# A graph layer's edge, attention and node stages, put into turns of two pairs with one wait each

**Profiler page.** One profiled execution on the slowest core, in us unless ns is written; L12 is line 12 of the kernel. 1 busy time (PEld: TensorE's weight loads), 2 busy tenths in 40 slices (PEclk: granted clock), 3 DMA queues, 4 the chain that ended last, 5 costly groups with the idle time before them and its releaser, 6 DMA issues.

```text
span 1769.5 us, 20646 instructions
## 1 busy us (share of the span) xinstructions
PE 1404.3 (79%) x7218; PEld 1015.6 (57%) x7218; DVE 971.7 (55%) x1890; ACT 764.0 (43%) x1617; POOL 1043.9 (59%) x1032
## 2 busy tenths in 40 slices
PE   5768788788788788787788787878888877978887
PEld 3435556556565556555565565656665655656666
DVE  4877775555545555545555444545455544545553
ACT  0223334445444444444444443445454444534442
POOL 6666666556565666665556665556665556655630
PEclk7889999899898899898889998989998989888999
DMA  8555554344443444443344443334444334433421
GB/s 318 193 203 188 171 165 124 110 126 125 125 139 112 118 129 123 126 141 108 108 117 137 128 126 112 114 114 131 135 127 123 113 115 132 120 118 110 118 83 36
DMA packets 107338, 232.77 MB, mean 132 GB/s; under 512 B 21729, under 2 KB 46561, under 8 KB 105185
## 3 DMA queue, kind: packets, MB, share of 16 engines
q0 software_dynamic: 49152, 134.28, 26.5%
q1 hardware_dynamic: 56640, 93.87, 16.3%
q10 hardware_dynamic: 1440, 3.29, 0.5%
HBM read 206.19 MB, written 25.17 MB: 131 GB/s over the span
## 4 chain that ended last, share of the span: by engine, by line
PE 43%; another core or an unknown queue 18%; DVE 16%; ACT 12%; issue 9%; DVEq 1%; DMA 0%; POOL 0%; ACTq 0%
PE both L666 16%; PE bank L696 11%; PE bank L706 9%; ACT msg L317 6%; DVE msg L514 4%; PE bank L666 4%; DVE mx L562 3%; DVE dif L566 3%; DVE onehot L528 3%; ACT bank L313 2%; PE bank L777 1%; ACT h L326 1%; PE both L830 1%; DVE aggT L551 1%
## 5 line engine op out<-in xcount | busy, mean ns | idle before, releaser
L287 POOL DMA_INDIRECT xg<-xb_dram,srcs x864 | 873.5, 1011 | 575.3 <-ACT bank L313 331.6
L514 DVE SCALAR_TENSOR_TENSOR msg<-bank,msg 128x512 fp32r<-128x512 f32 x512 | 347.8, 688 | 614.8 <-ACT msg L317 366.8
L317 ACT ACTIVATE msg<-bank 128x512 fp32r<-128x512 f32 x512 | 296.0, 598 | 823.2 <-remote 444.2
L706 PE MATMUL bank<-msg,onehot 128*128 128x512 f32 x1024 | 409.0, 482 | 188.6 <-DVE msg L514 126.3
L706 PEld LDWEIGHTS bank<-msg,onehot 128*128 128x128 f32 x1024 | 171.1, 202 | 326.4 <-issue 165.4
L696 PE MATMUL bank<-we,ea 64*128 64x256 f32 x2048 | 307.6, 421 | 4.2 <-DVE bank L423 2.3
L313 ACT COPY bank<-xg 128x512 f32<-128x512 f32 x432 | 258.4, 598 | 58.0 <-DVE msg L514 33.3
L696 PEld LDWEIGHTS bank<-we,ea 64*128 64x128 f32 x2048 | 187.1, 197 | 111.5 <-issue 80.0
L666 PE MATMUL both<-iwT,xT 128*128 128x256 f32 x256 | 106.4, 559 | 148.9 <-DVE dif L566 144.1
L287 POOL DMA_INDIRECT xg<-in_x_dram,srcs x160 | 169.5, 1059 | 87.4 <-issue 48.4
L666 PEld LDWEIGHTS both<-iwT,xT 128*128 128x128 f32 x256 | 69.4, 284 | 177.5 <-DVE dif L566 157.6
(11 more groups left out here) (105 smaller groups left out, 1334.4 us busy)
## 6 DMA issues: line engine op xcount, KB each, us to landing
ea<-in_ea_dram SPq DMA_DIRECT2D x128, 256.0 KB
xg<-xb_dram,srcs POOLq DMA_INDIRECT x864
xT<-in_xT_dram SPq DMA_DIRECT2D x32, 256.0 KB
aggT<-in_xT_dram SPq DMA_DIRECT2D x32, 256.0 KB
xrow<-in_x_dram SPq DMA_DIRECT2D x8, 1024.0 KB
xb_dram<-xrow SPq DMA_DIRECT2D x8, 1024.0 KB
oT_dram<-oT SPq DMA_DIRECT2D x32, 256.0 KB
xn<-in_x_dram SPq DMA_DIRECT2D x32, 256.0 KB
```

The lines of the kernel that those rows point to most:

```text
L287: pool.indirect_dma_start(xg[:, q % NX, n * C:(n + 1) * C], None, t["x"] if q < XB_PAIR else k.xb_dram[:, :], bass.IndirectOffsetOnAxis(k. ...
L317: nc.scalar.activation(msg[:, q % 4, 0, :], EA[q % 3][:, :], ACT.Relu).then_inc(s_mh, 1)
L514: nc.vector.scalar_tensor_tensor(msg[:, q % 4, 1, :], EA[q % 3][:, :], 0.0, msg[:, q % 4, 0, :].bitcast(fp32), ALU.max, ALU.subtract).then ...
L706: ins = nc.tensor.matmul(G[n % 2][:, :], onehot[:, n % 2, 2 * j + two, :], msg[:, q % 4, :, two * C:(two + 1) * C], start=j == 0 and two == 0,
```

**Starting point.**

| | before |
|---|---|
| time, median of 3 runs (lowest to highest) | 1783.68 us (1782.05 to 1798.61) |
| profiled execution: time, span | 1771.31 us, 1769.5 us |
| PE busy | 1404.3 us, 79% |
| PE weight loads busy | 1015.6 us, 57% |
| VectorE (DVE) busy | 971.7 us, 55% |
| ScalarE (ACT) busy | 764.0 us, 43% |
| GpSimd (POOL) busy | 1043.9 us, 59% |
| granted PE clock, mean | 0.905 of full speed |

**Computes.**

```python
ea  = edge_attr @ w_e + b_e
msg = relu(x[src] + ea)
agg = segment_sum(msg, dst, num_segments=N)
t   = x + agg
h_local = bn1(relu(t @ w1 + b1) @ w2 + b2 + x)
q, k, v = split(x.reshape(256, 32, 256) @ in_w.T + in_b)      # 4 heads of 64
attn    = softmax(q @ k.T / 8)                                # in groups of 32 nodes
h_attn  = bn2((attn @ v) @ out_w.T + out_b + x)
out = h_local + h_attn
out = bn3(out + relu(out @ m_w1 + m_b1) @ m_w2 + m_b2)
return layernorm(x + out)
```

**Modification.** A turn now holds two pairs, and a block of nodes eight turns. On PE a turn begins with the products of two pairs, whose wait for `s_seed` is the only one in most turns; then come the sums of the two pairs of the turn before, without a wait of their own. The seed of the odd pair now waits for one low more than before. Attention takes steps 3 to 12, of a range of two blocks' turns, the node stage 13 turns. Most waits of PE for other engines are left to the last blocks only. The high and low halves of a message have tensors of their own, and each is summed by a matmul of 256 columns into the same 256 columns; the join on VectorE is gone. The other 256 columns of the group's banks hold the iota and half of the edge bias, which VectorE now reads there.

```diff
-NODE_STEPS = 20
-LAST_START = 4 * (NG - 1) + 11
-NODE_START = [PI * (j + 2) for j in range(IT - 1)] + [LAST_START]
-SLOTS = LAST_START + NODE_STEPS
+NODE_TURNS = 13
+LAST_START = ND + 6
+NODE_START = [TI * (j + 2) + 1 for j in range(IT - 1)] + [LAST_START]
+TURNS = LAST_START + NODE_TURNS
...
+def heads_in(turn):
+
+    return [(i, turn - TI * i) for i in range(IT) if 0 <= turn - TI * i < 2 * TI]
...
             def seed(q):
                 act.wait_ge(s_xg[q % NX], 32 * (q // NX + 1))
-                act.wait_ge(s_ml, q - 2)
+
+                act.wait_ge(s_ml, q - 2 if q % 2 == 0 else q - 1)
                 nc.scalar.copy(EA[q % 3][:, :], xg[:, q % NX, :]).then_inc(s_seed, 1)
...
+            def early_attention(i, step):
+                if step == 5:
+                    if i == 0:
+                        act.wait_ge(s_vec, 16)
+                    biased(k.kT, X[0], vecT[:, V_INB + 2:V_INB + 4], ACT.Identity)
+                    biased(k.qT, X[2], vecT[:, V_INB:V_INB + 2], ACT.Identity)
+                if step == 10:
+                    if i == IT - 1:
+                        act.wait_ge(s_v, i + 1)
...
+            def early(turn):
+                if turn % 2 == 0 and 2 <= turn <= 2 * NG:
+                    copy_agg(turn // 2 - 1)
+                for i, step in heads_in(turn):
+                    early_attention(i, step)
+                for j, step in nodes_in(turn):
+                    early_node(j, step)
+
+            for turn in range(TURNS):
+                a, b = 2 * turn, 2 * turn + 1
+                if XB_PAIR <= a + 2 < NP:
+                    seed(a + 2)
+                if a < NP:
+                    high(a)
+                if a + 2 < XB_PAIR:
+                    early(turn)
+                if b < NP:
+                    high(b)
+                if a + 2 >= XB_PAIR:
+                    early(turn)
+                if XB_PAIR <= b + 2 < NP:
+                    seed(b + 2)
+                n = turn // 2 + 1
+                if turn % 2 == 0 and 2 <= n < NG:
+                    act.wait_ge(s_ea[n % NEA], 16 * (n // NEA + 1))
+                for i, step in heads_in(turn):
+                    late_attention(i, step)
+                for j, step in nodes_in(turn):
+                    late_node(j, step)
...
             def make_onehot(n):
                 nc.vector.tensor_tensor(
                     onehot[:, n % 2, :, :],
-                    k.iota[:, :].unsqueeze(1).to_broadcast([P, TG, P]),
+                    G[n % 2][:, 2 * P:3 * P].unsqueeze(1).to_broadcast([P, TG, P]),
                     k.rel[:, n, :].unsqueeze(2).to_broadcast([P, TG, P]),
-                    ALU.is_equal).then_inc(s_hot, 1)
-
-            def join_agg(n):
-                dve.wait_ge(s_high, n + 1)
-                nc.vector.tensor_tensor(k.agg[:, :], G[n % 2][:, C:2 * C], k.agg[:, :], ALU.add
-                                        ).then_inc(s_agg, 1)
+                    ALU.is_equal)
...
             def sum_pair(q):
                 n, j = q // PG, q % PG
-                pe.wait_ge(s_ml, q + 1)
+                if q >= NP - 2:
+                    pe.wait_ge(s_ml, q + 1)
                 for two in range(2):
-                    ins = nc.tensor.matmul(G[n % 2][:, :], onehot[:, n % 2, 2 * j + two, :],
-                                           msg[:, q % 4, :, two * C:(two + 1) * C],
-                                           start=j == 0 and two == 0,
-                                           stop=j == PG - 1 and two == 1)
+                    for half in (mh, ml):
+                        ins = nc.tensor.matmul(G[n % 2][:, 0:C], onehot[:, n % 2, 2 * j + two, :],
+                                               half[:, q % 4, two * C:(two + 1) * C],
+                                               start=j == 0 and two == 0 and half is mh,
+                                               stop=j == PG - 1 and two == 1 and half is ml)
                 ins.then_inc(s_seg, 1)
...
+                if step in (8, 9):
+                    b = step - 8
+                    if i == IT - 1 and b == 0:
+                        pe.wait_ge(s_dif, i + 1)
...
+            for turn in range(TURNS):
+                if turn < ND:
+                    products(turn)
+                if 1 <= turn <= ND:
+                    sum_pair(2 * turn - 2)
+                    sum_pair(2 * turn - 1)
+                if turn % 2 == 1 and 3 <= turn <= 2 * NG + 1:
+                    transpose_agg(turn // 2 - 1)
+                if turn < TI:
+                    weights(turn)
+                for i, step in heads_in(turn):
+                    attention(i, step)
+                for j, step in nodes_in(turn):
+                    node(j, step)
```

More of the change, by code:

```diff
@@ L218, in _ @@
                 load_part(m)
[L219 to L224, removed]
+            for turn in range(TURNS):
+                i, p = turn // TI, turn % TI
+                if turn % 2 == 1 and turn // 2 + 2 < NG:
+                    load_ea(turn // 2 + 2)
+                m = turn // 4
+                if turn % 4 == 3 and m < XB:
                     sp.wait_ge(s_xadd, 2 * m + 2)
@@ L227, in _ @@
                                  ).then_inc(s_xbst[m % 2], 16)
-                if slot % (2 * PG) == 2 and 2 <= m + 1 < XB:
+                if turn % 4 == 1 and 2 <= m + 1 < XB:
                     load_part(m + 1)
[L230 to L234, removed]
+                if p == 3 and i + AHEAD < IT:
                     preload(i + AHEAD)
-                if p == 12 and i + 1 < IT:
+                if p == 5 and i + 1 < IT:
                     load_xT(i + 1)
-                for j, step in nodes_in(slot):
-                    if step == 5:
+                for h, step in heads_in(turn):
+                    if step == 12:
+                        sp.wait_ge(s_oc, h + 1)
+                        sp.dma_start(k.oT_dram[h, :, :, :], k.oT[:, h % 2, :, :]
+                                     ).then_inc(s_ost[h % 2], 16)
+                for j, step in nodes_in(turn):
+                    if step == 4:
                         if j == 0:
@@ L430, in _ @@
             dve.wait_ge(s_ident, 4)
+            for n in range(2):
+                ins = nc.vector.tensor_copy(G[n][:, 2 * P:3 * P], k.iota[:, :])
+            step_of(ins)
             nc.vector.memset(k.eps[:, :], LN_EPS)
@@ L433, in _ @@
             dve.wait_ge(s_ber, 16)
+            for n in range(2):
+                ins = nc.vector.tensor_copy(G[n][:, 3 * P:4 * P], k.be_rows[:, n * P:(n + 1) * P])
+            step_of(ins)
             seed(0)
@@ L462, in _, with weights @@
             nc.vector.tensor_copy(k.bad_i[:, :], span)
-            def weights(slot):
-                if slot == 3:
+            def weights(turn):
+                if turn == 1:
                     dve.wait_ge(s_gam, 16)
@@ L480, in weights @@
                     step_of(ins)
-                if slot == 4:
+                if turn == 2:
                     settle()
@@ L506, in weights @@
                                             ALU.add)
-                if slot == 6:
+                if turn == 3:
                     dve.wait_ge(s_mc, 1)
@@ L632, in node @@
                     ins.then_inc(s_y, 1)
[L634 to L656, removed]
+            add_be(0)
+            make_onehot(0)
+            for turn in range(TURNS):
+                a, b = 2 * turn, 2 * turn + 1
+                if a + 2 < XB_PAIR:
+                    seed(a + 2)
+                if a < NP:
+                    low(a)
+                if b < NP:
+                    low(b)
+                if b + 2 < XB_PAIR:
+                    seed(b + 2)
+                n = turn // 2
+                if turn % 2 == 1:
+                    if 1 <= n <= NG:
+                        add_agg(n - 1)
+                    if n + 1 < 2 * XB:
+                        add_be(n + 1)
+                    if n + 1 < NG:
+                        make_onehot(n + 1)
+                if turn < TI:
+                    weights(turn)
+                for i, step in heads_in(turn):
+                    attention(i, step)
+                for j, step in nodes_in(turn):
                     node(j, step)
@@ L685, in products @@
                 n, h = d // 2, d % 2
-                if h == 0:
-                    pe.wait_ge(s_ea[n % NEA], 16 * (n // NEA + 1))
+                if h == 0 and n < 2:
+                    pe.wait_ge(s_ea[n], 16)
                 if 2 * d < XB_PAIR:
@@ L795, in node @@
                     ins.then_inc(s_p1, 1)
[L796 to L798 removed]
+                if step == 4:
+                    if j >= IT - 2:
                         pe.wait_ge(s_h1, j + 1)
[L800 to L807 removed]
@@ L808, in node @@
-                if step in (7, 9):
-                    half = step // 2 - 3
-                    if half == 0 and j >= IT - 2:
+                        pe.wait_ge(s_oc, IT)
+                    for b in range(CC):
+                        to = B[:, b * NB:(b + 1) * NB]
```

(56 more changed lines are left out.)

198 lines of the change are left out of this document (82 added, 116 removed).

**Forecast.** PE was taken to set the pace: 1404 us of work, 75 of weight loads, about 170 of idle time and 12 from profiled execution to median gave about 1660 us, range 1570 to 1750.

**Outcome.** Run time went up by 0.67%.

The kernel after takes 1790.47 us (median of 42 runs, 1775.89 to 1802.18) where the kernel before, run beside it, takes 1783.16 us (1763.07 to 1803.38, 42 runs). The ratio is 1.0067, 95% interval 1.0047 to 1.0088: 0.7% slower, where 7% faster was predicted. A ratio in this document compares, of each kernel, only the faster runs (those within 1.5% of its fastest), so that it differs a little from the quotient of the medians, which is 1.0041 here.

The account below looks back on a forecast made before the run.

Parts of the forecast that it names:

- the two waits: PE's steady waits before the change: value products for shifted scores, 77.4 us; pair sums for messages' low halves, 57.9 us.
- The change takes both waits out of the steady loop: Scores run two turns ahead of the value products; sums use messages that the turn's single wait already vouches for.
- The loop of a turn takes 4.6 to 5.0 us: Loop from products through highs, low and seed to next products: 4.6 to 5.0 us, against about 5.2 of PE work.
- The terms that are named: Two products 1.14 us, two highs 0.60 each, last low 0.69, seed 0.60, ScalarE's early work on average 0.75 a turn.
- About 170 us of idle time left: PE's remaining idle time: 60 us at start and end, 50 in score turns, 60 in light turns.
- 75 us for the weight loads of the halves: Sums need 1024 more matmuls, each with up to 0.15 us of weight load, of which half was counted.
- The iota's new place counts as nothing: Moving the iota that VectorE reads was counted as costing no time.
- The other side: PE can't run ahead, ScalarE or VectorE delays paid in full: 6.7 us a turn, 1840 us; slower by over 1%: 0.12.
- the 12 by which the median was to lie above the span: Allowance of 12 us in the forecast sum, since the median time lies above the profiled execution.

**Why the prediction was wrong.**

The change puts PE's work into turns with one wait each; 1660 us was predicted, from 1784, and 1790 measured: no gain, and 0.4% (by the medians) to 0.7% (by the ratio) slower.

**The main cause.** Most of PE's idle time in this kernel does not come from the order of its work but from late reports: while the indirect gathers move data, the semaphore by which PE tells that a matmul is in PSUM comes up to 5.5 us after the matmul's recorded end (in the kernel before up to 9.1 us). The whole change therefore moved the idle time and did not remove it: PE waited 169.9 us in 900 us of steady running before, at two places, and 170.5 us after, nearly all at one. With most of the gathers left out no report was late, PE was busy 96 to 97% of the steady stretch, its idle time over the whole run was 129 us in place of 371, and the turns took 1432 us, the old order 1440. So with prompt reports the whole change is worth 0.6%; most of what the two waits cost, which the prediction wanted to save, was not the order's.

The Trainium skill, page "SBUF — State Buffer", section "Who interferes with whom", says that "DMA never contends with a compute engine". The section is about ports of SBUF. Taken as a rule for the time of this kernel it does not hold: PE is busy 729.6 of 900 us with the gathers (81%) and 580.7 of 600 without (97%), and the measurement decides. By which path the gathers delay the reports, SBUF's ports or another, no run here shows.

**Step by step.**

- *"The change takes both waits out of the steady loop."* By name it does: neither is among PE's waits after the change. By time it doesn't, because both were in the main symptoms. In the kernel before, the scores ended at 1003.43 us by the record and were reported at 1011.82, so VectorE's part of the softmax came late and PE stood at the value products; a late report of products held up what ScalarE and VectorE make of them (`high`, `low`), and then the pair sums, in the same way. Without the gathers the old order's wait for the messages was gone, and its wait for the scores fell from 0.57 us a turn to 0.20, the part that was the order's own.
- *The loop of a turn takes 4.6 to 5.0 us, so that PE's own 5.2 us set the pace.* The terms that are named add up to 4.4 us; the rest of the 4.6 to 5.0 has no row. That PE's own work would set the pace was right where reports are prompt: with the gathers left out a turn takes 5.04 us, of which PE is busy 4.88. What was missing is the term between the recorded end of a turn's products and the first of the two `high`, with which ScalarE takes them up. It was counted as nothing; it measured 1.12, 2.50, 4.51 and 2.43 us in the even ones of a block's eight turns, 1.36 us on the mean of all eight. This is the step that failed. A turn took 6.79 us (900 us by 132.5 turns). Of the 1.75 us that this is above 5.04, 1.12 us is more idle time of PE, and 0.63 us is PE working slower: behind a gap of 3.66 us the granted clock was 0.59 of full speed, and in the steady stretch 0.90, against 1.00 without the gathers.
- *About 170 us of idle time left.* This is the mis-sized term of the sum: span less busy time was 371 us after the change, as it had been 365 before. Without the gathers it was 129.
- *75 us for the weight loads of the halves* (two sums of 256 columns in place of one of 512). This was too much for the sums themselves: with the turns kept and sums of 512 columns they take 1.37 us a turn, cut into halves 1.40, some 6 us in all. The kernel took 1722 us with the 512 columns (one run) and 1760 with halves; PE's busy time rose by 36 us, most of it in other matmuls, and why was not settled.
- *The iota's new place counts as nothing.* With iota and edge bias read from SBUF again the kernel after took 1773 us, 0.9886 of the kernel before instead of 1.0067: it cost some 1 to 2%.
- *The other side: PE can't run ahead any more, each delay is paid in full, 6.7 us a turn, 1840 us.* The time of a turn is near what happened (6.79 us), by luck: the delays were neither ScalarE's nor VectorE's own, and the kernel took 1790 us. It should have had the larger chance, since the profile of before already held its cause: ScalarE's highs waited 220.7 us of 900 for a setter that the profile could not name, and the same order of work kept PE busy 36.96 of 40 us as soon as the gathers ran out (1700 to 1740 us), against 238.85 of 300 in the middle.

**The sum, put right.** In the prediction's own terms: 1404 and 75 of PE work were 1415.5, the 170 of idle time were 371.4, and the 12 by which the median was to lie above the span were 3.6; together 1790.5 us. So the idle time was 201 us too low, and the other terms were 72 us too high.

By parts of the change: the new order alone took 1784 to about 1722 us, instead of the 1586 that the prediction had without its 75 us of loads (136 us of idle time and slower clock that stayed). The halves: about +37. No join, both halves in the same columns, and the bank shared with the iota: about +31 together (1790 less 1760).

What stays open: how the gathers delay the reports, and why halves and the shared bank cost what they do. The first two of these parts rest on one run of 1722 us. It is 41 us below the fastest of 42 runs of the kernel before and 32 below the fastest of 25 others, so that a gain is clear, but its size is not.

**What to carry to other kernels.**

Before pricing a new order of work, ask whether the waits that it removes are caused by the order: follow each back to the setter, and where the profile can't name one, compare the recorded end of the work with the time at which its semaphore changed. Here the wait that began with a late report moved with the work (169.9 us of 900 before, 170.5 after). A look at a stretch in which the suspected traffic is absent, such as the end of the run here, can show it without a new kernel (PE busy 37.16 of 40 us there); and a change made of an order and of layouts should be priced, and run, in these parts, since here the order gained some 68 us in its one run, and the layouts gave them back.

**What the runs showed of the hardware.**

Two things were not expected. The indirect gathers, 111 MB of them (134.28 less 23.08) with GpSimd's work for them, cost this kernel 20% (1790 to 1432 us), though no wait for a seed was put down to one: they did it by late reports of finished matmuls and by the lower granted clock behind gaps that these left in PE's work. Loads and stores of 94 MB alone did no such thing (0 of 990 reports late). Two thirds of the reports that were over 1 us late (69% of 318) came when GpSimd had paused, as it does when its buffers are full, a state of 25% of the time. And PE's recorded ends are no evidence of when its results can be used: 4.49 us lay between a recorded end (1015.10) and the next engine's start (1019.59) with ScalarE idle for the 5.85 us before, while ScalarE's own reports to VectorE were prompt: in that turn the first high ends at 1020.19 (1019.59 and 0.60) and the low starts at 1020.22.
